# A product by the identity behind each step of a recurrent chain on TensorE

## What was changed

`plan()` passes its list through `kept_busy`, which adds a stage "busy" behind each chain step at which as many "weigh" as "up" stages have gone by. TensorE alone acts on it: one product of the 128 x 128 identity with itself into the first 128 columns of YB[0]. It first waits for VectorE to have read what the last "down" stages left in the bank. Nothing reads the product. The stage falls behind 64 steps of the first chain and 43 of the second.

```diff
+def kept_busy(stages):
+
+    s, downs, weighed = [], 0, 0
+    for x in stages:
+        s.append(x)
+        downs += x[0] == "up"
+        weighed += x[0] == "weigh"
+        if x[0] == "state" and downs == weighed:
+            s.append(("busy", weighed))
+    return s
+
+
 def plan():
     drawn = [iter(work) for work in lists().values()]
     s = []
     for run in MERGE.split():
         number, _, count = run.partition("*")
         s += itertools.islice(drawn[int(number)], int(count or 1))
-    return s
+    return kept_busy(s)
...
                     last.then_inc(state_full, 1)
+                elif kind == "busy":
+                    if s[1]:
+                        pe.wait_ge(y_used, s[1])
+                    pe.matmul(YB[0][:, 0:P], ident[:, :], ident[:, :], start=True, stop=True)
```

## The computation

```python
def _step(Sm, inputs):
    q_t, k_t, v_t, beta_t = inputs
    Sk = jnp.einsum('bhde,bhe->bhd', Sm, k_t)
    delta = v_t - Sk
    Sm = Sm + beta_t[..., None] * jnp.einsum('bhd,bhe->bhde', delta, k_t)
    o_t = jnp.einsum('bhde,bhe->bhd', Sm, q_t)
    return (Sm, o_t)
S0 = jnp.zeros((batch, H, D, D), dtype=x.dtype)
_, outputs = jax.lax.scan(_step, S0, (q, k, v, beta))
...
x = x + _L0_attn_a_ref(_layernorm(x, axis=-1), ...)
x = x + _L0_ffn_ref(_layernorm(x, axis=-1), ...)
x = x + _L0_attn_b_ref(_layernorm(x, axis=-1), ...)
x = x + _L0_ffn_ref(_layernorm(x, axis=-1), ...)
```

## The kernel as it stood

| what | before |
|---|---|
| time, median of 3 runs | 655.57 us (647.64 to 656.29) |
| the profiled execution's own time, and its span | 643.19 us, 641.5 us |
| mean granted clock of TensorE | 0.818 of full speed |
| busy: TensorE, VectorE, ScalarE, GpSimd | 475.1, 360.2, 210.6, 188.4 us |
| chain steps on TensorE (line 883) | 2016 instructions, 51.6 us busy; idle before them, ended by ScalarE: 41.7 us |
| first chain, second chain | 285.6 to 356.9 us, 417.8 to 491 us |

### Its profile

The page is one execution under the profiler, slowest core; times in us unless marked ns, Lnnn a source line. Parts: engine busy times, 40 slices in busy tenths (PEclk is TensorE's granted clock), DMA queues, the critical chain, the costliest instruction groups (busy, mean ns, idle before and its releaser), DMA issues.

```text
span 641.5 us, 13515 instructions
## 1 busy us (share of the span) xinstructions
PE 475.1 (74%) x4910; PEld 391.3 (61%) x4910; DVE 360.2 (56%) x804; ACT 210.6 (33%) x598; POOL 188.4 (29%) x186
## 2 busy tenths in 40 slices
PE   0675469797888679588166899944789999778980
PEld 0211048477786669564155799733668998767980
DVE  5788831476056977856899999786000424502110
ACT  1552325653454322302322230012334224333640
POOL 3332710124230330720554445425000320440004
PEclk9986668998999899988555799865575989867995
DMA  5200313133542220100000000004011123254522
GB/s 170 66 1 0 99 51 90 59 97 112 152 120 70 71 58 14 34 5 2 1 3 2 2 1 1 1 2 132 8 47 50 51 60 89 80 162 113 157 85 66
DMA packets 31638, 38.20 MB, mean 60 GB/s; under 512 B 4267, under 2 KB 17750, under 8 KB 31574
## 3 DMA queue, kind: packets, MB, share of 16 engines
q1 hardware_dynamic: 29526, 33.15, 18.3%
q0 software_dynamic: 2048, 4.20, 2.2%
HBM read 32.09 MB, written 5.24 MB: 58 GB/s over the span
## 4 chain that ended last, share of the span: by engine, by line
PE 39%; DVE 23%; issue 18%; POOL 7%; DMA 5%; ACT 4%; DVEq 2%; SPq 2%; ACTq 0%; POOLq 0%
PE ZB L813 8%; PE YB L827 8%; PE CB L883 5%; PE WB L858 5%; PE WB L904 3%; POOL acc L675 3%; PE WB L717 2%; PE ZB L765 2%; POOL by_pos L668 2%; ACT ST L1031 2%; DVE ring L1102 2%; DMA acc<-by_pos 1%; DVEq L497 1%; PE WB L775 1%; DMA by_pos<-FN,pos 1%
## 5 line engine op out<-in xcount | busy, mean ns | idle before, releaser
L992 ACT ACTIVATE hidM<-ZB,b_cols 128x128 f32<-128x128 f32 x368 | 105.2, 369 | 155.2 <-PE ZB L813 155.0
L1232 DVE SCALAR_TENSOR_TENSOR acc<-YB,wt,acc 128x128 f32 x92 | 32.2, 350 | 181.0 <-PE YB L827 122.0
L827 PE MATMUL YB<-w,hidM 128*128 x736 | 110.2, 297 | 25.2 <-DVE acc L1232 17.7
L827 PEld LDWEIGHTS YB<-w,hidM 128*128 128x128 f32 x736 | 99.0, 209 | 32.9 <-issue 31.7
L813 PE MATMUL ZB<-xT,w 128*128 x736 | 112.2, 302 | 6.4 <-issue 3.4
L813 PEld LDWEIGHTS ZB<-xT,w 128*128 128x128 f32 x736 | 102.7, 216 | 11.5 <-issue 11.3
L883 PE MATMUL CB<-ST,unfolded 32*32 32x8 f32 x2016 | 51.6, 203 | 41.7 <-ACT ST L1031 41.7
L858 PE MATMUL WB<-ident,ring 128*128 128x128 f32 x512 | 71.8, 304 | 9.6 <-POOL ring L684 9.6
L883 PEld LDWEIGHTS CB<-ST,unfolded 32*32 32x32 f32 x2016 | 39.9, 140 | 62.4 <-ACT ST L1031 55.4
L858 PEld LDWEIGHTS WB<-ident,ring 128*128 128x128 f32 x512 | 68.6, 218 | 10.6 <-POOL ring L684 10.0
L684 POOL TENSOR_TENSOR ring<-qkvb,kt 128x512 f32<-128x512 f32 x24 | 36.4, 1525 | 83.6 <-DVE kt L1295 32.9
(11 more groups left out here) (164 smaller groups left out, 610.6 us busy)
## 6 DMA issues: line engine op xcount, KB each, us to landing
w<-in_L_ffn_W SPq DMA_DIRECT2D x100, 256.0 KB, 2.7
acc<-by_pos SPq DMA_DIRECT2D x8, 256.0 KB, 3.0
done_by_pos<-acc SPq DMA_DIRECT2D x32, 64.0 KB, 1.6
X<-in_L_attn_a_residual SPq DMA_DIRECT2D x8, 128.0 KB, 2.7
out<-X SPq DMA_DIRECT2D x8, 128.0 KB, 2.3
by_pos<-FN,pos POOLq DMA_INDIRECT x32
acc<-done_by_pos,pos POOLq DMA_INDIRECT x32, 2.6
unfolded<-in_L_attn_a_w_fc SPq DMA_DIRECT2D x1, 64.0 KB
```

The lines of the kernel that those rows point to most:

```text
L827: last = pe.matmul(YB[kk % 2][:, 0:C], hidM[:, kk % 2, c, :], w2[:, bass.ds(experts[k % LOADED], 1), c, :], start=(c == 0), stop=(c == FC ...
L992: last = act.activation(hidM[:, kk % 2, c, :], ZB[kk % 2][:, c * P:(c + 1) * P], ACT.Relu, bias=b1_cols[:, bass.ds(bias[k % LOADED], 1), c])
```

## Timing with the edit

Slower: a run takes 2.5% more time than it did.

| what | before | with the change |
|---|---|---|
| time, median | 651.61 us (646.43 to 656.29) | 666.33 us (663.81 to 668.75) |
| ratio, with its 95% interval | 1 | 1.0253 (1.0142 to 1.0364) |
| the profiled execution's own time, and its span | 643.19 us, 641.5 us | 665.03 us, 663.3 us |
| mean granted clock of TensorE | 0.818 | 0.819 |

Ratios are taken from the faster executions of each kernel alone, medians and ranges from all. The kernel is slower by 2.5%, clear of noise; whether by more than 2% the interval leaves open. The two profiled executions lie 21.8 us apart, more than the medians (14.7 us), because the one of before was among the shortest. Where times are read from traces, it is the 21.8 us that is divided.

The account below looks back on a forecast made before the run. The prediction took TensorE's granted clock to decide: 7.7 us in the first chain, 1.5 us for projections, 1 and 1.8 us in the second made 12 us, about 6.5 us after clock gained back. It forecast 662 us, range 649 to 671 us.

Parts of the forecast that it names:

- The case held likeliest: Whole kernel: time within 2% of before, chance 0.62; slower by over 2% had 0.30, faster by over 2% had 0.08.
- One product costs 0.50 us at half clock and 0.22 us at full clock: Identity product behind a chain step: priced from groups, four taking 2.00 us at half clock, eight 1.79 us at full.
- the 0.41 us of the sum: Chain step: TensorE's own work, 0.41 us, plus 0.50 us for the product gave about 0.91 us at half clock.
- At full clock the product fits into the gap and costs nothing: Chain steps at full clock: the 0.22 us product fits TensorE's 0.32 us idle gap before ScalarE's copy is back.
- Half clock for most of the steps: Both chains: 0.22 us of added work per 0.73 us was doubted to hold the clock at full.
- The first chain costs 7.7 us, being on the path: First chain, 317 to 357 us: 43 steps, each 0.18 us longer at half clock, 7.7 us in all.
- Products delaying the projections before it: 1.5 us: Projections before the first chain's stretch on the path: delayed by the products, 1.5 us.
- The second chain 1 us beside the sort and 1.8 us behind it: Second chain: 33 steps beside the sort, mostly absorbed, cost 1 us; the ten steps behind it 1.8 us.
- Some clock gained back: Whole kernel: some of TensorE's clock regained, leaving about 6.5 us of the 12 us cost.
- the sum of 12 us: Whole kernel: 7.7 us first chain, 1.5 us projections, 1 us and 1.8 us second chain, before clock gained back.
- The rival forecast: Whole kernel: clock stays full, groups shrink from 2.00 to 0.90 us, about 646 us; no chance of its own given.

## Review

### Why the forecast held, and which of its terms was wrong

The forecast was 662 us, slower by 1%, with 649 to 671 us as its range; measured were 666.33 us. That the times lie so near is in part luck. The forecast added 6.5 us to the 655.57 us known then; the kernel before came to 651.61 us with one execution more, so the change cost 14.7 us by the medians, over twice what was forecast. The case held likeliest, a change within 2% (0.62), is not what the 2.5% shows, though its interval (1.4 to 3.6%) leaves it open.

**The main cause of the outcome: behind a chain step a 128 x 128 identity product holds TensorE for 0.73 us at half clock, where the wait for ScalarE that it was to fill is 0.32 us; so the step grows from 0.73 to 1.07 us. With 32 x 32 weights in the same products the step was 0.73 us again and the kernel as fast as before (ratio 0.997, 0.992 to 1.002); with the large weights and 32 columns in place of 128 it was 0.90 us.**

- *"One product costs 0.50 us at half clock and 0.22 us at full clock"*: this is the term that was mis-sized. It measured 0.73 and 0.42 us. The forecast divided the length of a group of four products (2.00 us) by four. But a group has a part that comes once, when TensorE goes back to the small weights of a chain step. Call p what each product adds and f what comes once: 4 p + f = 2.00 and p + f = 0.73 give p = 0.42 and f = 0.31 us at half clock, and two products behind each step measured 1.15 us, which is 2 p + f. At full clock one product held TensorE for 0.42 us and two for 0.64 us, so p = 0.22 and f = 0.20 us; the group of eight behind the forecast's 0.22 us is followed by a product with weights of its own shape and has no f. A lone product pays the whole f. (The step's own part is 0.34 us in the chain of waits, not the 0.41 us of the sum; with that, 0.50 us would have lengthened a step by 0.11 us only.)
- The trace shows where f lies: behind a lone product the next small weights wait 0.23 us after the product's own loads, though the state has long been there. They begin 0.08 us before the product ends by its record (335.03 and 335.11 us), and so they do with 32 columns (341.91 and 341.99 us), so it seems that they wait for the product and not only for its weights; the ends of matmuls are modelled in the profile.
- The price of a lone product could have been read in the trace of before: line 914, a product of the same shape between others with weights of one row, held TensorE for 0.42 us at full clock (and in the kernel after, where the clock was half, for 0.73 us).

```profile
405.99 0.49 PE L914 MATMUL WB<-w_out,TR 128*128 128x128 f32 x2
406.41 0.48 PE L913 MATMUL WB<-b_out,ones 1*128 1x128 f32 x2
```

- The Trainium skill bears on this: "TensorEngine Tiling (Array Packing)", Key Properties, says that changing the tiling mode, not only the tile, drains TensorE. The trace agrees as far as it reaches: going from 128 x 128 to 32 x 32 weights has that idle 0.23 us, and with 32 x 32 weights throughout it is gone. With 32 columns in place of 128 behind the large weights it is 0.06 us.
- *"At full clock the product fits into the gap and costs nothing"*: nearly right. The step was 0.76 us in place of 0.73 us.
- *"Half clock for most of the steps"*: right. Of the steps with nothing but a product behind them, 61 took 1.06 or 1.07 us and 21 took 0.75 or 0.76 us. The mean granted clock stayed at 0.819 (0.818 before).
- *"The first chain costs 7.7 us, being on the path"*: right in the mechanism, half the size. 43 steps at 0.18 us were forecast; a step at half clock grew by 0.34 us, and the stretch by 14.7 us. With the products in the first chain only, the kernel was 12.2 us slower than before by the medians.
- *"Products delaying the projections before it: 1.5 us"*: nothing. The steps behind the pause near 310 us, in which TensorE waits for ScalarE, start at 317.16 us, before at 317.36 us. From 290 to 295 us the clock was 1.00 in all five traces with products behind the steps (the change and its four variants), and 0.66 in the one trace of before.
- *"The second chain 1 us beside the sort and 1.8 us behind it"*: right in sum by luck. From its start to its transposes it took 3.1 us more, but 2.8 us of them beside the sort of the tokens by expert and 0.3 us behind it. The chain, not the sort, now ends last: the 33 steps, up to the transpose of the sorted rows, take 34.8 us, before 32.0 us with 3.79 us of waiting for those rows. With products behind the first chain only, the second took 71.4 us, against 73.5 us before and 76.6 us with the change, so the products themselves may cost some 5 us there.
- *"Some clock gained back"*, which lowered the sum of 12 us to 6.5 us: it did not come in sum. Leaving it out would have given 668 us. Against the 21.8 us between the two traces the sum of 12 us is short by 7.0 us in the first chain and 5.0 us behind it, and has 1.5 us for the projections that did not come.
- Missing from the sum were 5.0 us between the chains. The next timeline, of the kernel after, shows how the delay went on (line 1319 belongs to the stage "prod", line 929 is the bias in the projection of the output). VectorE waits, since the accumulations that free its buffers stand behind the chain in TensorE's order (12.9 us of such waits from 357 to 380 us, 0.2 us before); later TensorE waits 4.41 us for VectorE, and then runs at half clock:

```profile
368.67 0.69 DVE L1319 TENSOR_TENSOR ring<-qkvb,kt 128x512 f32<-128x512 f32 x1 [7.78 <-PE WB L870]
...
413.30 0.48 PE L929 MATMUL WB<-b_out,ones 1*128 1x128 f32 x2
...
421.30 0.76 PE L929 MATMUL WB<-b_out,ones 1*128 1x128 f32 x2 [4.41 <-DVE X L1136]
...
422.72 0.79 PE L929 MATMUL WB<-b_out,ones 1*128 1x128 f32 x2
```

The wait of 4.4 us, and products of 0.79 in place of 0.48 us behind it, stand in all three kernels whose first chain had large weights in a single product (the change, the products in the first chain only, and the 32 columns); with the 32 x 32 weights the wait was 1.01 us. That the clock fell because of the wait is read from these traces and was not tried by itself.

The rival forecast, about 646 us with the clock held at full, failed at its condition: the clock fell to half in both chains, in the second one 3 us after its start.

### What to carry to other kernels

Work that is to fill a wait must be priced as it stands alone, between its neighbours, and not as a share of a group of its kind: the group hides a cost that comes once, here 0.31 of 0.73 us. A filler with weights of the same tile shape as the work around it cost nothing measurable here, one with other weights cost 0.34 us a step at half clock and 0.03 us at full clock. And a filler that is to hold the clock has to do so and still be shorter than the wait: here one product left the clock at half in 61 of 82 steps and, at half clock, outlasted the wait; two kept it at full in the second chain and outlasted the wait there too.

### What the runs showed of the hardware that was not expected

- TensorE's records can be busy without a break and the clock stay half: with 32 x 32 weights they covered 39.89 of 40.00 us in the first chain at a granted clock of 0.50, with the change 10.00 of 10.00 us from 340 to 350 us. (The ends of matmuls are modelled, so a busy record is not yet work in every moment.) In the first chain with two products TensorE was busy nearly throughout, too, and came to full clock only near 360 us; in the second it stayed at full.
- By the records, the next weights can load while a product runs that uses the same rows of the array. The timeline after, where a group of large products follows the lone one:

```profile
346.04 0.50 PEld L902 LDWEIGHTS YB<-ident 128*128 128x128 f32 x2
346.04 0.80 PE L902 MATMUL YB<-ident 128*128 128x128 f32 x2
...
346.42 1.83 PEld L870 LDWEIGHTS WB<-ident,ring 128*128 128x128 f32 x8
```

The group's loads begin 0.38 us after the product's first, while the product runs until 346.84 us (a modelled end); those of a chain step begin 0.73 us after it. The Trainium skill, "TensorE: Matmul & The Clock Gate", The mechanism (in the part on packing small matmuls), says that a weight load overlaps running matmuls only where the row group differs; just before, it also has loads pulled ahead where they go to the background weight buffer. Here large loads overlapped with the same rows, so the records speak against the first sentence taken alone; to which buffer they went, no run here shows.
